# Eleven full tiles instead of five carry the small tiles' register loads, and two reorderings around them

**Trace summary.** How to read it: one execution, slowest core, us unless ns; L and a number is a source line. 1 busy time by engine, 2 the same in 40 slices (tenths; PEclk the granted TensorE clock), 3 DMA queues, 4 the chain that set the end, 5 groups by cost and what they waited for, 6 DMA issues and landing times.

```text
span 685.9 us, 21479 instructions
## 1 busy us (share of the span) xinstructions
PE 655.3 (96%) x6779; PEld 578.2 (84%) x6780; DVE 473.9 (69%) x1328; ACT 342.7 (50%) x771; POOL 303.3 (44%) x420
## 2 busy tenths in 40 slices
PE   8899999999999998899999999999999899999993
PEld 6799999999999888798889898998778788888882
DVE  5667887888887866778657565565554547777773
ACT  4668767777777665432424233332323325454541
POOL 7323476676777454761523233232322323333332
PEclk9989999999999999999999999999999999999997
DMA  5234355545544446236333232333321223333322
GB/s 198 65 107 143 125 160 167 171 141 161 167 156 138 146 139 181 80 89 174 36 62 48 47 46 48 46 55 55 48 49 33 40 49 56 50 50 55 52 32 23
DMA packets 51325, 63.25 MB, mean 92 GB/s; under 512 B 4577, under 2 KB 46951, under 8 KB 51111
## 3 DMA queue, kind: packets, MB, share of 16 engines
q1 hardware_dynamic: 37695, 43.94, 21.4%
q0 software_dynamic: 13440, 18.14, 15.7%
q10 hardware_dynamic: 104, 0.04, 0.0%
HBM read 37.39 MB, written 24.63 MB: 90 GB/s over the span
## 4 chain that ended last, share of the span: by engine, by line
PE 47%; DVE 5%; issue 4%; POOL 3%; DMA 1%; DVEq 1%; POOLq 0%; ACT 0%; ACTq 0%
PE banks L1713 16%; PE banks L1691 14%; PE banks L1730 8%; PE banks L1752 7%; POOL routed L802 2%; PE banks L1703 1%; DMA out_dram<-prob_t,meta 1%; DVE prob L1241 1%; POOL l_exp L785 1%; DVEq L624 1%; PE banks L1742 1%; DVE prob_t L1259 1%; DVE v_area L1243 1%; DVE prob_t L1263 0%; DVE xn_t L1248 0%
## 5 line engine op out<-in xcount | busy, mean ns | idle before, releaser
L945 ACT ACTIVATE stage<-banks,bias_t 128x256 f32<-128x256 f32 x200 | 83.8, 470 | 176.3 <-PE banks L1691 175.3
L1691 PE MATMUL banks<-xn_t,w_hi 128*128 128x256 f16 x800 | 133.1, 273 | 3.7 <-issue 1.9
L1713 PE MATMUL banks<-w,prob 128*128 x800 | 132.6, 273 | 3.1 <-DVE v_area L1243 2.3
L839 POOL DMA_INDIRECT out_dram<-prob_t,meta x46 | 72.7, 1580 | 128.7 <-DVE prob_t L1263 113.0
L1691 PE MATMUL banks<-xn_t,w_lo 128*128 128x256 f16 x400 | 109.0, 273 | 0.0
L1713 PE MATMUL banks<-w,v_area 128*128 x400 | 109.0, 273 | 0.0
L1691 PEld LDWEIGHTS banks<-xn_t,w_hi 128*128 x800 | 77.2, 98 | 15.3 <-issue 6.3
L1713 PEld LDWEIGHTS banks<-w,prob 128*128 128x128 f16 x800 | 78.2, 98 | 13.5 <-issue 4.4
L960 ACT ACTIVATE stage<-banks,bias_t 128x128 f32<-128x128 f32 x168 | 52.7, 363 | 66.8 <-PE banks L1730 66.0
L802 POOL DMA_INDIRECT routed<-row,pos x64 | 69.8, 1091 | 27.9 <-issue 14.6
L1622 PEld LDWEIGHTS banks<-v_area,prob_t 128*128 128x128 f32 x640 | 74.9, 194 | 5.4 <-issue 1.2
(11 more groups left out here) (250 smaller groups left out, 1324.0 us busy)
## 6 DMA issues: line engine op xcount, KB each, us to landing
stage<-in_L_ffn_w_dram SPq DMA_DIRECT2D x32, 512.0 KB, 4.8
x_row<-routed SPq DMA_DIRECT2D x25, 265.0 KB
x_in<-in_x_dram SPq DMA_DIRECT2D x16, 256.0 KB, 3.9
x_res<-in_x_dram SPq DMA_DIRECT2D x16, 256.0 KB
out_dram<-x_res SPq DMA_DIRECT2D x16, 256.0 KB, 2.8
x_row<-routed SPq DMA_DIRECT2D x21, 132.5 KB, 2.2
routed<-pad_rows SPq DMA_DIRECT2D x9, 265.0 KB
out_dram<-prob_t,meta POOLq DMA_INDIRECT x67, 3.8
```

What stands on the lines that cost most here:

```text
L839: pool.indirect_dma_start(out[:, :], bass.IndirectOffsetOnAxis(ap=meta_of(j, pj)[:, b, E:E + 1].bitcast(U32), axis=0), y[:, pj, b], None, ...
L945: ins = act.activation(hid[:, c], H[:, q, c % PER * SLOTS:(c % PER + 1) * SLOTS], ACT.Gelu_apprx_tanh, bias=k.bias_t[:, bass.ds(e * HC + c ...
L1691: mm = pe.matmul(H[:, q, c % PER * SLOTS:(c % PER + 1) * SLOTS], w[:, bass.ds(e, 1), i, c * P:(c + 1) * P].rearrange("p a n -> p (a n)"), ...
L1713: mm = pe.matmul(Y[pj][:, b * D:(b + 1) * D], h[:, pj, c, b * P:(b + 1) * P], w[:, bass.ds(e, 1), c, :].rearrange("p a n -> p (a n)"), sta ...
```

**Starting point.**

| | us |
|---|---|
| three runs, median (lowest, highest) | 685.94 (685.66, 686.71) |
| the profiled execution's own time | 687.67 |
| its span | 685.9 |
| TensorE matmul busy | 655.3 (96% of the span) |
| VectorE busy | 473.9 (69%) |
| ScalarE busy | 342.7 (50%) |
| GpSimd busy | 303.3 (44%) |
| stage 400 to 490 us: TensorE matmul busy, of 90 us | 90.0 |
| stage 490 to 550 us: TensorE matmul busy, of 60 us | 54.3 |

**Reference program.**

```python
x = x + tanh(g_xattn) * cross_attention(layernorm(x), ctx)      # 4096 tokens of 256
xf = layernorm(x).reshape(-1, 256)
probs = softmax(xf @ w_router)                                   # 8 experts
topk_w, topk_idx = top_k(probs, 2)
h = gelu(einsum('te,ieh->tih', xf, w1) + b1)                     # 256 -> 1024
y = einsum('tih,ihe->tie', h, w2) + b2                           # 1024 -> 256
x = x + tanh(g_ffn) * sum(y * weights, over the two chosen experts)
```

**Modification.** The loop's range is cut, so that the written-out steps behind it are 14 to 24 in place of 20 to 24, and the 21 loads are spread over them: on TensorE one after the second quarter of a step's first layer and one between the two halves of the second layer; on ScalarE and VectorE at most two at the head of a step. On VectorE the low half of tile 5's rows comes ahead of the finishes of tiles 2 and 3, with the splits of tile 4. In `second_layer` of tile 24 TensorE waits for the hidden layer quarter by quarter, where it waited for all four.

```diff
-LOOP_TILES = range(8, FULL_TILES - 5 - (FULL_TILES - 5) % 2)
+PRELOAD_TILES = -(-SMALL_TILES // 2)
+LOOP_TILES = range(8, FULL_TILES - PRELOAD_TILES - (FULL_TILES - PRELOAD_TILES) % 2)
...
                 finish_rows(1, 0, 1)
+                for q in range(HID_BANKS):
+                    split_hidden(4, 0, q)
+                low_rows(5)
                 finish_rows(2, 1, 0)
-                tile_pipeline(dve, step, 4)
+                finish_rows(3, 1, 1)
+                tile_pipeline(dve, step, 5)
...
                 def second_layer(j, e, pj, b):
-                    ready(pe, h_lo_sb, j, HID_BANKS)
+                    last = isinstance(j, int) and j == FULL_TILES - 1
+                    if not last:
+                        ready(pe, h_lo_sb, j, HID_BANKS)
                     ready(pe, y_bias, j - 2, SB)
                     n = 0
                     for c in range(HC):
+                        if last and b == 0 and c % PER == 0:
+                            ready(pe, h_lo_sb, j, HID_BANKS, c // PER + 1)
...
                         for q in range(HID_BANKS):
                             first_layer(j, e, q)
-                            small_experts(pe, experts, j, q, HID_BANKS)
+                            if q == 1:
+                                small_experts(pe, experts, j, 0, 2)
...
                         for b in range(SB):
                             second_layer(j, e, pj, b)
+                            if b == 0 and isinstance(j, int):
+                                small_experts(pe, experts, j + 1, 1, 2)
```

**Forecast.** TensorE was taken to bound the kernel from tile 4 on. From 685.94 us, 7.6 us for the spread loads and 1.1 us for the tile 5 wait came off, giving 677.2 us, with a range of 675.2 to 680.6.

**After the run.** The kernel now needs 1.5% less time.

The changed kernel takes 674.31 us (median of four runs, 672.95 to 675.15), the kernel before 685.8 us in the same comparison: a ratio of 0.9847, with a 95% interval of 0.9826 to 0.9869. That is 11.5 us less, by the interval between 9.0 and 11.9 us. The profiled execution took 673.61 us, with a span of 671.6 us, and TensorE's mean granted clock was 0.991 (0.986 in the profile before).

The account below looks back on a forecast made before the run.

Parts of the forecast that it names:

- TensorE bounds the full tiles: From tile 4 to the end TensorE was taken to bound the kernel, with looped steps following every 10.91 us without a gap.
- work already queued covers a load: In the written-out steps, four loads a step at least 2.6 us apart would be covered, giving back 7.6 us.
- 1.07 us would stay lost: Of the 8.7 us lost in steps 20 to 24, 1.07 us was put down to the loop's exit, moving to step 14.
- the 1.1 us wait for the low half of tile 5: At tile 5, two finishes leave the low half's way, so TensorE's 1.1 us wait goes and no new wait comes.
- the quarterly waits of tile 24 bring nothing: In the second layer of tile 24, waiting by quarters gains nothing, because VectorE is done long before.
- the queue might never fill at four loads a step: Strongest way to slower: 21 loads each cost about 0.7 us, 14.7 us in all, ending about 691 us; slower: chance 0.03.
- the tile 5 term: The 1.1 us taken off the forecast for TensorE's wait for the low half of tile 5.

**Why the prediction was right, and where it was not.**

The main cause of the measured outcome is where TensorE's own register loads stand. In the kernel before they stood 1.3 us apart in steps 20 to 24, and those five steps took 63.24 us; spread at least 2.6 us apart over steps 14 to 24 they cost nothing, and the steps take 54.36 us. With the spreading alone the kernel took 675.07 us beside 684.2 (ratio 0.986), with TensorE's loads alone put back to steps 20 to 24 it took 680.94 us (ratio 0.9944 in place of 0.9847), and with VectorE's and ScalarE's alone put back 675.05 us. The spreading makes the distance between two loads larger and the loads in a step fewer, four in place of six; no run tells these two apart.

- That TensorE bounds the full tiles, so that its gaps are the kernel's time: right. Steps 20 to 24 became 8.9 us shorter and the step between the first layers of tiles 4 and 5 1.3 us, together 10.2 us, and the ratio of the times gives 0.0153 x 685.8 = 10.5 us.
- That work already queued covers a load which stands 2.6 us behind the one before: right as to the outcome. The steps with four loads take 10.92 us, the same as the looped ones with two. The three loads that passed unseen in a crowded step are the step's own at its head and those behind the first and second quarters; the gap after 36 matmuls stands at the fourth. In the Trainium skill, "Perfetto Trace Analysis", section "Sequencer Loop", the engine's sequencer pushes engine instructions into a queue and executes control instructions itself. If a register load counts as a control instruction, the traces agree, since the matmuls ran on past three loads and broke only later. "TensorE: Matmul & The Clock Gate", the table at its head, again of the Trainium skill, gives that queue as 64 deep; no run here measures the depth.
- That 1.07 us would stay lost because they belong to the way out of the loop: wrong, and this is the step that failed. The whole 8.9 us came back, not 7.6. The loop is left at step 14 now without a mark (steps 10.9 us apart), and with TensorE's loads put back to steps 20 to 24 and the loop still left at step 14, step 20 was again the longer one, 13.02 us against 12.15. With the loads of all three engines put back and the loop left at step 14, step 20 took 13.34 us; in the kernel before it took 13.50, so by these two some 0.16 us at most belong to the way out. What sets step 20 apart is that it holds five of the 21 loads, two of them in a row behind its first quarter, where the others hold four. That the fifth load costs the 0.9 us or so is inferred from this; no kernel took it away alone.
- That the 1.1 us wait for the low half of tile 5 goes and no new wait takes its place: right in the traces, where the step went from 12.22 to 10.92 us. Its size varies with how late VectorE comes from the routing: the old order cost 0.4 us in one execution and 1.4 in another. In the times of the reordering alone (683.39 us beside 684.2, interval 0.9976 to 1.001) it can't be told from nothing.
- That the quarterly waits of tile 24 bring nothing: right as far as the traces go. The gap before that second layer is 0.51 us before, 0.43 us after, and 0.49 us with the old wait and the spread loads, and in these three it is "issue", not a wait for VectorE.
- That the queue might never fill at four loads a step, which would end at 691 us: not so; no gap is left from step 14 to the small tiles.
- The sum came out at 677.2 us, 2.9 us above the measured 674.31, and the measured median lies 0.9 us below the range, which began at 675.2. Of the 2.9 us the written-out steps make 1.3 (1.07 for the loop's exit and 0.2 for the two transposes that step 24 does not have), and the tile 5 term 0.2. The remaining 1.4 us lie outside the two stretches and have no cause in the traces. The kernel before alone read 685.8, 684.2 and 683.31 us in three comparisons, so the ratio, not the difference of two numbers, is the measure: 0.9847 of the 685.94 us from which the sum began is 675.4 us, just inside the range, and the ratio's interval is 1.5 us wide to either side.

A rival reading of the profile of before deserves its own sentence, for TensorE's waits there, 486 to 554 us, put 2.3 us down to VectorE's `v_area`, and register loads stood in VectorE's part of the chain of waits:

```profile
PE banks L1713 <- DVE v_area L1243: 2.3, 4, 0.8
```

It falls: with VectorE's loads spread and only TensorE's crowded, 7.1 of the 8.9 us were lost. The second layer that began at 510.36 us, after one of these waits, is that of tile 20, and VectorE had made the last of its splits at 499.33 us; the splits that VectorE was busy with at 510 us were those of tile 21. The timelines of TensorE and of VectorE, the kernel before:

```profile
510.36 0.41 PE L1713 MATMUL banks<-w,prob 128*128 x2 [0.55 <-DVE v_area L1243]
```

```profile
498.64 0.69 DVE L1243 TENSOR_TENSOR v_area<-stage,prob 128x512 f16<-128x512 f32 x1
```

The other engines' loads do add something while TensorE's are crowded: with all three put back the stretch from step 20 to the small tiles took 62.66 us against 61.47. By what path they do so stays open, and so does most of the last 0.5 us to the 63.2 us of the kernel before.

**What to carry to other kernels.**

Scalar work in the list of the engine that bounds a kernel, such as a register load, is free only while the engine has enough queued in front of it: read the gaps between equal runs of matmuls, and space such work evenly over all the steps that have room rather than packing it where it is last possible. Before blaming an oddly long step on a boundary such as the end of a loop, count what that step holds. And when a wait is put down to another engine, ask which semaphore could carry it: VectorE had done what that second layer needed 11 us before it began.

**What the runs showed of the hardware.**

- Three register loads passed on TensorE with 1.3 us between them before the first gap appeared (36 matmuls unbroken in 3.93 us, then 0.23 us). In the chain of waits the piece behind a gap is longer too: 12 matmuls took 1.48 us after a gap and 1.31 us without, 48 took 5.43 us and 5.24 us. In step 22 of the kernel before the gaps themselves make 0.96 us of the 1.51 us lost.
- A step with four loads at 2.6 us or more took 10.92 us, and one with six, five of them 1.3 us or less apart from the one before, 12.1 to 12.5 us. So the cost is not a fixed price per load; at what distance or number of loads it begins, no run shows.
- Writing out six more steps in place of looping them cost no time that the traces show: instruction fetches rose from 53 to 59 packets on the first instruction queue and from 33 to 36 on the second, and no step there became longer.
- Register loads of VectorE and ScalarE, put back to the crowded places, cost steps 20 to 24 nothing while TensorE's were spread (54.36 us in both), and 1.2 us while TensorE's were crowded (62.66 against 61.47).
